# Rank, router and the third norm's transposes move from a ring of two PSUM banks into scores banks

## The chip, the cores and the metric

The kernel runs on one core of one Trainium2 chip. The metric is the device time of one execution in microseconds (us); the median of three runs of the kernel before is 564.46 us (564.24 to 565.05). TensorE is called PE here (PEld are its weight loads), VectorE DVE, ScalarE ACT, GpSimd POOL, SyncE SP.

## The reference, cut to what matters

Input x is (8, 256, 256), a context of the same shape, 16 heads of 64, 4 experts with 1024 hidden units.

```
x1 = layernorm(x);  xn = layernorm(x1) * gamma + beta
q = xn @ w_q;  k, v = split(ctx @ w_kv)
attn = softmax((q/8) k^T) per head;  a = (attn v) @ w_out + b_out
x = x + a * tanh(gate)
z = layernorm(x)                                   # the "third norm"
expert = argmax(z @ Wr + br)                       # the router, one expert per row
x = x + (relu(z @ We1[expert] + be1[expert]) @ We2[expert] + be2[expert])
```

Products whose errors could change an argmax are made of three fp32r products (high by high, high by low, low by high parts), so each value is split into a `_hi` and a `_lo` tile.

## The kernel before, in words

The work has two phases. **Attention** goes over the 8 batches ("blocks", b = 0 to 7), each in 4 steps (gq = 0 to 3) of four heads; n = 4b + gq counts the 32 steps. Then the rows, sorted by expert in DRAM by their rank, go through the **expert phase** in 19 tiles of 128 rows. Each engine runs a program written out by hand (`body`), in order; semaphores join them.

One attention step on PE (L1228 onward, `body`): the next step's first q and k pair (`project_qk(n+1, 0)`), a job of the step (out projection, v projection), the transposes of the probabilities of heads 0 and 1 (`transpose_p`), `project_qk(n+1, 1)`, another job, the transposes of heads 2 and 3, the next step's scores in two halves (`scores(n+1, 0)` fills scores banks 0 and 1, `scores(n+1, 1)` banks 2 and 3), then `attend(n)`. Meanwhile DVE takes the scores' maxima (L797), ACT the exponentials head by head (L590), DVE inverts the sums, POOL scales the probabilities (L489) and PE transposes them, ACT copies them back (L598).

PSUM has 8 banks: four for scores (`s_ps`), two for transposes and attention output (`t_ps`), and two, `m_ps`, that all other PE results share as a **ring**. The lists PRE to AFTER (L232 to 240) number these results as jobs; job jb goes to bank jb % 2, PE raises `m_done` when it is written, DVE raises `m_free` when it has emptied it, and PE starts job jb when `m_free` shows that jobs up to jb - 2 are emptied. The change concerns three of them, all of which serve block b - 1 or b - 2 while block b is computed:

- "tf" (gq = 2, after "v1b"): four 128x128 transposes of the third norm's output `xf`; DVE copies the bank to `xt_f` (`xf_evacuate`, L835). Seven in the attention phase.
- "lg" (gq = 3, after "v0b"; in the last block ahead of the step's first `transpose_p`): the router, 8 matmuls with `xt_f` as weights (L1199); DVE adds the bias (`logits`, L839) and finds the expert (`choose`, L845 to 851). Seven.
- "rk0" (gq = 0, after "out0"): the rank within the expert, 4 matmuls (L1206, L1207); DVE copies it (`ranks`, L856). Six. A seventh, of batch 6, goes to scores bank 0 in the last step already, and batch 7's three jobs come after the attention phase in the ring.

DVE frees ring banks in the order of the jobs. In a step with gq = 2 its order is: `qk_low(n+1, 1)` (L792), `x_low` (L766), the copy of v1b (L777), `xf_evacuate`. In a step with gq = 3: `qk_low(n+1, 1)`, the copy of v0b, `logits`, `choose`.

Of the kernel before, what the change touches and what calls it, by code (L numbers as in the profile page):

```python
# [9 lines left out]
ALU = mybir.AluOpType  # L10
# [3 lines left out]
B, S, D = 8, 256, 256  # L14
# [24 lines left out]
def attention_and_routed_ffn(nc, x, ctx, gamma, beta, w_q, w_kv, w_out, b_out, gate,  # L39
# [3 lines left out]
    with es:  # L43
# [145 lines left out]
        oh_done, ol_done = sem("oh_done"), sem("ol_done")  # L189

        m_done, m_free = sem("m_done"), sem("m_free")
        rk6_done = sem("rk6_done")

        var_done, rstd_done, xn_done = sem("var_done"), sem("rstd_done"), sem("xn_done")
# [28 lines left out]
        def wait(eng, s, value):  # L223

            if not (isinstance(value, int) and value <= 0):
# [5 lines left out]

        PRE = ("pc", "px", "v0a", "qa", "qb", "v0b")  # L232
        FIRST = ("qa0", "qb0", "pc", "qa1", "qb1", "px", "qa2", "v1a", "qb2", "v1b", "qa3", "v0a", "qb3", "v0b")
        SECOND = ("qa0", "out0", "qb0", "pc", "qa1", "out1", "qb1", "px", "qa2", "v1a", "qb2", "v1b", "tf",
                  "qa3", "v0a", "qb3", "v0b", "lg")
        JOBS = ("qa0", "out0", "rk0", "qb0", "pc", "qa1", "out1", "qb1", "px", "qa2", "v1a", "qb2", "v1b", "tf",
                "qa3", "v0a", "qb3", "v0b", "lg")
        LAST = ("qa0", "out0", "rk0", "qb0", "qa1", "out1", "qb1", "qa2", "v1a", "qb2", "v1b", "tf", "lg")
        AFTER = ("out0", "out1", "tf", "lg", "rk")
        LISTS = [PRE, FIRST, SECOND] + [JOBS] * (B - 3) + [LAST, AFTER]  # L240

# [7 lines left out]

        def bank_of(jb):  # L250
            return m_ps[jb % 2]

        def wq_ap(w, dc, hp):
            c = (CQ + 2 * dc) * CH + hp * P
# [453 lines left out]
        def _(dve):  # L708
# [120 lines left out]

            by_expert = lambda tl: tl[:, :].rearrange("p (t e) -> p t e", e=E)  # L830

            def xf_evacuate(jb, split):
                dve.wait_ge(xt_done, split)
                dve.wait_ge(m_done, jb + 1)
                v.tensor_copy(xt_f[:, :], bank_of(jb)[:, :]).then_inc(m_free, 1)  # L835

            def logits(jb):
                dve.wait_ge(m_done, jb + 1)
                v.tensor_tensor(by_expert(lgb), bank_of(jb)[:, 0:TB * E].rearrange("p (t e) -> p t e", e=E),  # L839
                                br_c[:, :].unsqueeze(1).broadcast_to((P, TB, E)), ALU.add).then_inc(m_free, 1)  # L840

            def choose(jb):

                dve.wait_ge(m_free, jb + 1)
                link(v.tensor_reduce(best[:, :], by_expert(lgb), AX.X, ALU.max))  # L845
                link(v.tensor_tensor(by_expert(eq), by_expert(lgb),
                                     best[:, :].unsqueeze(2).broadcast_to((P, TB, E)), ALU.is_ge))
                weights = e_w[:, :].unsqueeze(1).broadcast_to((P, TB, E))
                link(v.tensor_tensor(by_expert(score), by_expert(eq), weights, ALU.mult))
                link(v.tensor_reduce(top[:, :], by_expert(score), AX.X, ALU.max))  # L850
                v.tensor_tensor(by_expert(hot), weights, top[:, :].unsqueeze(2).broadcast_to((P, TB, E)),
                                ALU.is_equal).then_inc(hot_done, 1)

            def ranks(jb):
                dve.wait_ge(m_done, jb + 1)
                v.tensor_copy(rkc[:, :], bank_of(jb)[:, 0:2 * TB * E]).then_inc(m_free, 1)  # L856

            def places(b):

# [41 lines left out]
            def body(b, gq, p, n, first, last):  # L901
                if n > 0:
                    maxima(n, 0)
                    maxima(n, 1)
                    maxima(n, 2)
                    inverse_sums(n, 0)
                    maxima(n, 3)
                    inverse_sums(n, 1)
                    out_low(n - 1)
                if gq == 0 and not last:  # L910
                    norm_a(b + 1)
                inverse_sums(n, 2)
                if n + 1 < NQ:
                    qk_low(n + 1, 0)
                inverse_sums(n, 3)
                if gq < 2 and not first:
                    residual(b - 1, gq, job(b, f"out{gq}"))
                if gq == 0 and b >= 2:
                    ranks(job(b, "rk0"))
                if gq == 2:  # L920
                    v_evacuate(job(b, "v1a"), 1, 0)
                if gq == 3 and not last:
                    v_evacuate(job(b, "v0a"), 0, 0)

                if gq == 1 and not last:
                    norm_b(b + 1)
                if gq == 2 and not first:
                    ffn_norm_b(b - 1)
                if gq == (1 if last else 3) and b >= 2:
                    dve.wait_ge(m_free, job(b, "rk0") + 1)  # L930
                    places(b - 2)
                if n + 1 < NQ:
                    qk_low(n + 1, 1)
                if first:
                    split_lo(OUT[gq])

                if gq == 0 and not last:
                    ctx_low(b + 1, job(b, "pc"), 1 - p)
                if gq == 1 and not last:
                    x_affine(b + 1, job(b, "px"))  # L940
                if gq == 1 and not first:
                    ffn_norm_a(b - 1, job(b, "out1"))
                if gq == 2:
                    if not last:
                        x_low(b + 1, 1 - p)
                    v_evacuate(job(b, "v1b"), 1, 1)
                    if not first:
                        xf_evacuate(job(b, "tf"), B if last else b + 2)
                        ffn_columns(b - 1)
                if gq == 3:  # L950
                    if not last:
                        v_evacuate(job(b, "v0b"), 0, 1)
                    if not first:
                        logits(job(b, "lg"))
                        choose(job(b, "lg"))

            quads(body)

# [27 lines left out]
            ffn_norm_b(B - 1)  # L986
            ffn_columns(B - 1)
            w1_low(6, 7)
            xf_evacuate(job(B, "tf"), B)
            w1_low(7, 9)  # L990
            logits(job(B, "lg"))
            choose(job(B, "lg"))
            w1_low(9, 11)
            ranks(job(B, "rk"))
            dve.wait_ge(m_free, job(B, "rk") + 1)
            places(B - 1)

# [105 lines left out]
        def _(pe):  # L1103
# [28 lines left out]
            def transposes(jb, src):  # L1132

                wait(pe, m_free, jb - 1)
                for t in range(TB):
                    for c in range(DC):
                        last = nc.tensor.transpose(bank_of(jb)[:, c * S + t * P:c * S + (t + 1) * P],  # L1137
                                                   src[:, t * D + c * P:t * D + (c + 1) * P], ident[:, :])
                last.then_inc(m_done, 1)

            def scores(n, k):

                pe.wait_ge(m_free, qk_job(n, k) + 1)
                slot = 2 * (n % 2) + k
                parts = ((qk_hi_sb, qk_hi_sb), (qk_hi_sb, qk_lo_sb), (qk_lo_sb, qk_hi_sb))
                for t in range(TB):
                    for i, (qw, kw) in enumerate(parts):
                        for j in range(2):
                            last = mm(s_ps[2 * k + j][:, t * S:(t + 1) * S], q_of(qw, slot, j, t), k_of(kw, slot, j),  # L1149
                                      start=(i == 0), stop=(i == 2))  # L1150
                            if t == TB - 1 and i == 2:
                                last.then_inc(s_done, 1)
# [37 lines left out]
                wait(pe, m_free, jb - 1)  # L1190
                project_out_pairs(jb, t, p, 0, HP).then_inc(m_done, 1)

            def router(b):

                jb = job(b, "lg")
                pe.wait_ge(m_free, max(jb - 1, job(b, "tf") + 1))
                for t in range(TB):
                    for c in range(DC):
                        last = mm(bank_of(jb)[:, t * E:(t + 1) * E], xt_f[:, c * S + t * P:c * S + (t + 1) * P],  # L1199
                                  wr_c[:, c * E:(c + 1) * E], start=(c == 0), stop=(c == DC - 1))  # L1200
                last.then_inc(m_done, 1)

            def rank(b, bank):

# [21 lines left out]
            def body(b, gq, p, n, first, last):  # L1226
# [13 lines left out]
                        pe.wait_ge(wlo_done, split_before(OUT))  # L1240
                    project_out(job(b, "out0"), 0, 1 - p)
                if gq == 0 and b >= 2:
                    pe.wait_ge(m_free, job(b, "rk0") - 1)
                    rank(b - 2, bank_of(job(b, "rk0"))).then_inc(m_done, 1)
                if gq == 1 and not first:
                    project_out(job(b, "out1"), 1, 1 - p)
                if gq == 2:
                    project_v(job(b, "v1a"), 1, 0, p)
                if gq == 3 and not last:
                    project_v(job(b, "v0a"), 0, 0, 1 - p)  # L1250
                if gq == 3 and last:
                    router(b)
                transpose_p(n, 0)
                transpose_p(n, 1)
                if more:
# [7 lines left out]
                if gq == 2:  # L1263
                    project_v(job(b, "v1b"), 1, 1, p)
                    if not first:
                        pe.wait_ge(xf_done, b)
                        transposes(job(b, "tf"), xf[:, :])
                if gq == 3 and not last:
                    project_v(job(b, "v0b"), 0, 1, 1 - p)
                    if not first:  # L1270
                        router(b)
                transpose_p(n, 2)
                transpose_p(n, 3)
                if more:
# [19 lines left out]

            pe.wait_ge(xf_done, B)
            transposes(job(B, "tf"), xf[:, :])
            router(B)
            pe.wait_ge(m_free, job(B, "rk") - 1)
            rank(B - 1, bank_of(job(B, "rk"))).then_inc(m_done, 1)

# [94 lines left out]
```

## Time and profile before

| | before |
|---|---|
| median of three runs | 564.46 us |
| the profiled execution: time, span | 566.87 us, 565.2 us |
| PE busy | 522.0 us, 92% |
| DVE, ACT, POOL busy | 64%, 54%, 38% |
| mean granted PE clock | 0.970 of 2.4 GHz |
| share of the chain of waits that ended last | PE 88%, DVE 5%, ACT 2%, DMA 2% |

An engine's busy time is the time covered by its instructions. Matmuls are pipelined: each takes longer than the distance to the next one's start, so for PE the distances between starts say more than durations. A matmul of 256 columns starts 0.12 us after the one before it, one of 512 columns is followed after 0.23 us, one of 128 columns or a transpose after 0.11 us.

### The profile page before, as it was taken

Reading aid. Unit: us, or ns where it says so; the run is one execution under the profiler, and the core shown is the slowest. Engines: PE = TensorE matmul, PEld = TensorE weight load, DVE = VectorE, ACT = ScalarE, POOL = GpSimd, SP = SyncE. Lnnn points to the kernel's source line nnn. Section 1 sums busy time; section 2 is a strip of 40 time slices with the busy share of each in tenths; the row PEclk is TensorE's granted clock in tenths of the full one; section 3 lists DMA queues with packets and bytes.
Section 4 is the critical chain, followed back from the end, with each engine's and each line's share of the span. In section 5 each row is a group of like instructions: output and inputs, shape, how many; then the busy total and the mean of one; then the engine's idle time right before and its main releaser. Section 6 shows DMA issues by size and latency. Waiting matters only on the chain.

```text
span 565.2 us, 11689 instructions
## 1 busy us (share of the span) xinstructions
PE 522.0 (92%) x4202; PEld 455.8 (81%) x4202; DVE 363.4 (64%) x879; ACT 304.8 (54%) x865; POOL 212.2 (38%) x260
## 2 busy tenths in 40 slices
PE   2899999999999999999999999999617999999995
PEld 2678898888888789888888988987516999999994
DVE  3887657656756874776676587466799455555552
ACT  4777666676656766666675666767541111111220
POOL 1254443254352445344445334544220222222331
PEclk9999999999999999999999999998857999999998
DMA  8600061000000000000000000007940011111100
GB/s 271 221 22 1 1 248 69 1 21 0 2 20 21 1 20 20 1 16 25 2 1 20 1 2 21 29 1 249 298 135 11 30 39 39 34 46 39 39 20 16
DMA packets 20566, 29.00 MB, mean 51 GB/s; under 512 B 2335, under 2 KB 17056, under 8 KB 20384
## 3 DMA queue, kind: packets, MB, share of 16 engines
q1 hardware_dynamic: 13488, 14.09, 8.4%
q10 hardware_dynamic: 5344, 9.96, 4.9%
q0 software_dynamic: 1680, 4.22, 2.1%
q8 instruction: 35, 0.57, 0.4%
q14 instruction: 19, 0.16, 0.1%
HBM read 22.06 MB, written 6.60 MB: 51 GB/s over the span
## 4 chain that ended last, share of the span: by engine, by line
PE 88%; DVE 5%; ACT 2%; DMA 2%; issue 1%; POOL 1%; SPq 0%; POOLq 0%; DVEq 0%; ACTq 0%
PE bank L1110 18%; PE bank L1111 17%; PE bank L1112 17%; PE bank L1176 10%; PE bank L1163 10%; PE bank L1149 9%; PE bank L1330 3%; PE bank L1137 2%; PE bank L1199 1%; ACT p_sb L590 1%; DVE w_lo L962 1%; DMA w_lo<-in_w_kv 1%; PE bank L1310 1%; DVE w_lo L745 1%; DMA expert_rows<-stage,pos_i 0%
## 5 line engine op out<-in xcount | busy, mean ns | idle before, releaser
L489 POOL TENSOR_TENSOR p_sb<-p_sb,inv_sum 128x512 f32<-128x512 f32 x128 | 131.7, 1043 | 166.8 <-DVE inv_sum L803 166.8
L590 ACT ACTIVATE p_sb<-bank,neg_max 128x256 f32<-128x256 f32 x256 | 118.9, 478 | 33.4 <-DVE neg_max L797 33.4
L598 ACT ACTIVATE pt_sb<-bank 128x512 f32<-128x512 f32 x128 | 70.2, 605 | 63.1 <-PE bank L1163 62.9
L797 DVE TENSOR_REDUCE neg_max<-bank 128x2 f32<-128x512 f32 x128 | 81.3, 679 | 11.2 <-PE bank L1149 11.2
L792 DVE TENSOR_TENSOR qk_lo_sb<-bank,qk_hi_sb 128x512 fp32r<-128x512 f32 x64 | 44.1, 689 | 57.5 <-ACT qk_hi_sb L585 57.5
L699 ACT ACTIVATE h1t_hi<-bank 128x512 fp32r<-128x512 f32 x38 | 20.7, 596 | 104.9 <-PE bank L1330 104.9
L1163 PE MATMUL bank<-ident,p_sb 128*128 128x128 f32 x512 | 68.0, 276 | 3.3 <-POOL p_sb L489 1.5
L1163 PEld LDWEIGHTS bank<-ident,p_sb 128*128 128x128 f32 x512 | 58.9, 143 | 6.8 <-POOL p_sb L489 4.0
L1176 PE MATMUL bank<-pt_sb,v_sb 128*64 128x256 f32 x512 | 62.3, 385 | 0.0
L590 ACT ACTIVATION_READ_ACCUMULATOR p_sb<-bank,neg_max 128x1 f32 x256 | 53.9, 210 | 0.0
L548 POOL DMA_INDIRECT out_x<-y_sb,idx x19 | 19.1, 1004 | 88.8 <-DVE y_sb L1069 88.8
L585 ACT ACTIVATE qk_hi_sb<-bank 128x512 fp32r<-128x512 f32 x64 | 38.6, 604 | 24.1 <-PE bank L1112 21.7
L1176 PEld LDWEIGHTS bank<-pt_sb,v_sb 128*64 128x64 f32 x512 | 33.9, 136 | 18.0
L1110 PE MATMUL bank<-w_hi,h1t_hi 128*128 x152 | 43.1, 284 | 1.1 <-DVE h1t_lo L1053 1.1
L1111 PE MATMUL bank<-w_lo,h1t_hi 128*128 x152 | 43.0, 283 | 0.0
L1112 PE MATMUL bank<-w_hi,h1t_lo 128*128 x152 | 42.9, 282 | 0.0
L1110 PE MATMUL bank<-xt_hi,w_hi 128*128 128x256 f32 x128 | 42.2, 330 | 0.1
L1149 PE MATMUL bank<-qk_hi_sb 64*128 64x256 f32 x256 | 39.6, 305 | 1.3 <-DVE qk_lo_sb L792 1.3
L1110 PE MATMUL bank<-wo_hi,o_hi 128*128 128x256 f32 x128 | 37.3, 291 | 0.0
L1111 PE MATMUL bank<-wo_lo,o_hi 128*128 128x256 f32 x128 | 36.6, 286 | 0.0
L1112 PE MATMUL bank<-wo_hi,o_lo 128*128 128x256 f32 x128 | 36.5, 285 | 0.0
L1111 PE MATMUL bank<-xt_lo,w_hi 128*128 128x256 f32 x128 | 36.3, 283 | 0.0
(145 smaller groups left out, 1351.5 us busy)
## 6 DMA issues: line engine op xcount, KB each, us to landing
w_lo<-in_we ACTq DMA_DIRECT2D x4, 1024.0 KB, 9.3
w_lo<-in_we ACTq DMA_DIRECT2D x1, 4096.0 KB, 22.8
xg<-expert_rows SPq DMA_DIRECT2D x19, 129.5 KB, 2.1
c_in<-in_ctx SPq DMA_DIRECT2D x8, 256.0 KB, 2.7
expert_rows<-xn SPq DMA_DIRECT2D x5, 388.5 KB, 10.0
x_all<-in_x SPq DMA_DIRECT2D x1, 1792.0 KB, 10.5
w_lo<-in_w_kv SPq DMA_DIRECT2D x3, 512.0 KB, 6.9
x_all<-in_be ACTq DMA_DIRECT2D x1, 1536.0 KB, 7.8
```

The lines of the kernel that those rows point to most:

```text
L489: g.tensor_tensor(pv, pv, rs, ALU.mult).then_inc(norm_done, 1)
L585: a.activation(qk_pair(qk_hi_sb, 2 * (n % 2) + k), bank_of(jb)[:, :], ACT.Copy).then_inc(qk_hi, 1)
L590: last = a.activation(p_sb[:, (h * TB + t) * S:(h * TB + t + 1) * S], s_ps[h][:, t * S:(t + 1) * S], ACT.Exp, bias=neg_max[:, h * TB + t:h ...
L598: a.activation(pt_sb[:, h * TB * S:(h + 1) * TB * S], t_ps[h % 2][:, :], ACT.Copy).then_inc(pt_done, 1)
L792: v.tensor_tensor(qk_pair(qk_lo_sb, slot), bank_of(qk_job(n, k))[:, :], qk_pair(qk_hi_sb, slot).bitcast(F32), ALU.subtract).then_inc(m_fre ...
L797: v.tensor_reduce(neg_max[:, h * TB:(h + 1) * TB], s_ps[h][:, :].rearrange("p (t k) -> p t k", t=TB), AX.X, ALU.max, negate=True).then_inc ...
L1110: mm(outp, lh, rh, start=first and k == 0, stop=False)
L1111: mm(outp, lh, rl, start=False, stop=False)
L1112: last = mm(outp, ll, rh, start=False, stop=final and k == n - 1)
L1149: last = mm(s_ps[2 * k + j][:, t * S:(t + 1) * S], q_of(qw, slot, j, t), k_of(kw, slot, j), start=(i == 0), stop=(i == 2))
L1163: last = nc.tensor.transpose(t_ps[h % 2][:, kt * S + t * P:kt * S + (t + 1) * P], p_sb[:, c:c + P], ident[:, :])
L1176: last = mm(o_ps[half(j), k * S:(k + 1) * S], v_sb[:, c:c + DH], pt_sb[:, ((2 * k + j) * TB + kt) * S:((2 * k + j) * TB + kt + 1) * S], st ...
```

## The change

The three jobs leave the lists of the ring in the attention phase. They write to scores banks 2 (rank) and 3 (transposes, router), with two semaphores of their own, `side_done` and `side_free`. Each now waits on PE until the exponentials that read this bank are done, and the second half of the next scores waits until DVE has emptied the bank. The router of the last block moves from before the transposes of heads 0 and 1 to behind them. The three jobs of batch 7 stay in the ring.

```diff
-        SECOND = (..., "v1b", "tf", "qa3", "v0a", "qb3", "v0b", "lg")
+        SECOND = (..., "v1b", "qa3", "v0a", "qb3", "v0b")
...  JOBS loses "rk0", "tf", "lg" (19 jobs to 16), LAST too (13 to 10)
+        STEP_OF = {"rk0": 0, "tf": 2, "lg": 3}
+        SIDE = [(b, name) for b in range(B) for name in ("rk0", "tf", "lg") if b >= (2 if name == "rk0" else 1)]
+        def side(b, name):
+            return s_ps[2 if name == "rk0" else 3], side_done, side_free, SIDE.index((b, name))
+        def sides_before_scores(n):
+            b, gq = divmod(n - 1, 4)
+            return sum((c, STEP_OF[name]) <= (b, gq) for c, name in SIDE)
...
             def scores(n, k):
                 pe.wait_ge(m_free, qk_job(n, k) + 1)
+                if k == 1 and n > 0:
+                    wait(pe, side_free, sides_before_scores(n))
...
                 if gq == 0 and b >= 2:
-                    pe.wait_ge(m_free, job(b, "rk0") - 1)
-                    rank(b - 2, bank_of(job(b, "rk0"))).then_inc(m_done, 1)
+                    pe.wait_ge(exp_done, 4 * n + 3)
+                    rank(b - 2, side(b, "rk0")[0]).then_inc(side_done, 1)
...
-                if gq == 3 and last:
-                    router(b)
                 transpose_p(n, 0)
                 transpose_p(n, 1)
...
                         pe.wait_ge(xf_done, b)
-                        transposes(job(b, "tf"), xf[:, :])
+                        pe.wait_ge(exp_done, 4 * n + 4)
+                        transposes_into(side(b, "tf")[0], xf[:, :]).then_inc(side_done, 1)
                 if gq == 3 and not last:
                     project_v(job(b, "v0b"), 0, 1, 1 - p)
-                    if not first:
-                        router(b)
+                if gq == 3 and not first:
+                    pe.wait_ge(exp_done, 4 * n + 4)
+                    pe.wait_ge(side_free, side(b, "tf")[3] + 1)
+                    router(side(b, "lg"))
                 transpose_p(n, 2)
                 transpose_p(n, 3)
...
-                pe.wait_ge(m_free, max(jb - 1, job(b, "tf") + 1))      (in router)
...  on DVE, xf_evacuate, logits, choose and ranks take the bank and the semaphores as an argument
```

## Rows read from the trace of the kernel before

**Rows 1.** Busy time in stretches: us, engines' busy time (count), granted clock, DMA.

```profile
67.00:387.50 320.50, 319.50 (x2795) 277.29 (x2794) 213.87 (x550) 209.98 (x631) 141.16 (x153) 1.00 0.08 26
390.90:394.40 3.50, 3.50 (x18) 3.13 (x17) 2.27 (x6) 3.39 (x8) 2.73 (x3) 0.51 1.07 381
394.40:404.50 10.10, 7.18 (x60) 6.15 (x59) 6.37 (x22) 6.72 (x13) 1.05 (x4) 1.00 1.09 372
404.60:421.40 16.80, 4.01 (x17) 3.48 (x17) 14.09 (x54) 8.42 (x16) 4.92 (x8) 0.50 0.66 158
```

**Rows 2.** Weight loads by line, 67 to 387 us: busy, mean ns | idle before, releaser.

```profile
L1199 PEld LDWEIGHTS bank<-wr_c,xt_f 128*128 128x128 f32 x48 | 5.8, 191 | 2.7 <-DVE qk_lo_sb L792 2.7
L1137 PEld LDWEIGHTS bank<-ident,xf 128*128 128x128 f32 x28 | 2.9, 140 | 3.6 <-issue 3.6
L1206 PEld LDWEIGHTS bank<-hot,upper 128*128 128x128 f32 x12 | 1.8, 190 | 0.0
```

**Rows 3.** Timeline of PE, a gq = 2 step: start us, us, instruction, [idle before].

```profile
235.67 0.39 PE L1112 MATMUL bank<-w_hi,ct_lo 128*128 128x512 f32 x1
235.90 1.03 PE L1163 MATMUL bank<-ident,p_sb 128*128 128x128 f32 x8
...
239.45 0.39 PE L1112 MATMUL bank<-w_hi,ct_lo 128*128 128x512 f32 x1
239.96 0.63 PE L1137 MATMUL bank<-ident,xf 128*128 128x128 f32 x4
240.43 1.04 PE L1163 MATMUL bank<-ident,p_sb 128*128 128x128 f32 x8
...
242.21 0.28 PE L1149 MATMUL bank<-qk_hi_sb 64*128 64x256 f32 x2
```

**Rows 4.** Timeline of DVE beside it, and at the router one step later.

```profile
239.12 0.69 DVE L792 TENSOR_TENSOR qk_lo_sb<-bank,qk_hi_sb 128x512 fp32r<-128x512 f32 x1 [0.43 <-ACT qk_hi_sb L585]
...
240.93 0.68 DVE L835 COPY xt_f<-bank 128x512 f32<-128x512 f32 x1
...
252.79 0.17 DVE L839 TENSOR_TENSOR lgb<-bank,br_c 128x8 f32<-128x8 f32 x1 [0.39 <-PE bank L1199]
```

**Rows 5.** Timeline of PE at rank's and the context's transposes, gq = 0.

```profile
261.58 0.28 PE L1206 MATMUL bank<-hot,upper 128*128 128x8 f32 x2
...
264.29 0.60 PE L1137 MATMUL bank<-ident,c_in 128*128 128x128 f32 x4
264.73 1.04 PE L1163 MATMUL bank<-ident,p_sb 128*128 128x128 f32 x8
```

**Rows 6.** Timeline of PE at the router, gq = 3.

```profile
251.29 0.39 PE L1112 MATMUL bank<-w_hi,ct_lo 128*128 128x512 f32 x1
251.70 1.05 PE L1199 MATMUL bank<-wr_c,xt_f 128*128 128x4 f32 x8
```

**Rows 7.** Timeline of ACT: the last exponential's end in three steps.

```profile
236.64 0.26 ACT L590 ACTIVATION_READ_ACCUMULATOR p_sb<-bank,neg_max 128x1 f32 x1
...
258.53 0.21 ACT L590 ACTIVATION_READ_ACCUMULATOR p_sb<-bank,neg_max 128x1 f32 x1
...
389.81 0.23 ACT L590 ACTIVATION_READ_ACCUMULATOR p_sb<-bank,neg_max 128x1 f32 x1
```

**Rows 8.** Timeline of POOL: the fourth head's scaling in the gq = 2 step.

```profile
237.17 1.04 POOL L489 TENSOR_TENSOR p_sb<-p_sb,inv_sum 128x512 f32<-128x512 f32 x1 [0.36 <-DVE inv_sum L803]
```

**Rows 9.** Timeline of PE in the last step, n = 31.

```profile
389.09 1.06 PE L1163 MATMUL bank<-ident,p_sb 128*128 128x128 f32 x8 [0.54 <-DVE o_lo L810]
390.68 1.94 PE L1163 MATMUL bank<-ident,p_sb 128*128 128x128 f32 x8 [0.52 <-ACT pt_sb L598]
392.27 0.56 PE L1110 MATMUL bank<-wo_hi,o_hi 128*128 128x256 f32 x1
```

**Rows 10.** Timeline of DVE in the last step: from the logits to the choice.

```profile
390.16 0.15 DVE L839 TENSOR_TENSOR lgb<-bank,br_c 128x8 f32<-128x8 f32 x1
...
391.90 0.17 DVE L851 TENSOR_TENSOR hot<-e_w,top 128x8 f32<-128x8 f32 x1
```

More of the change, by code:

```diff
@@ L191, in attention_and_routed_ffn @@
         m_done, m_free = sem("m_done"), sem("m_free")
+        side_done, side_free = sem("side_done"), sem("side_free")
         rk6_done = sem("rk6_done")
@@ L233, in attention_and_routed_ffn @@
         FIRST = ("qa0", "qb0", "pc", "qa1", "qb1", "px", "qa2", "v1a", "qb2", "v1b", "qa3", "v0a", "qb3", "v0b")
[L234 to L238, printed above, removed]
+        SECOND = ("qa0", "out0", "qb0", "pc", "qa1", "out1", "qb1", "px", "qa2", "v1a", "qb2", "v1b",
+                  "qa3", "v0a", "qb3", "v0b")
+        JOBS = ("qa0", "out0", "qb0", "pc", "qa1", "out1", "qb1", "px", "qa2", "v1a", "qb2", "v1b",
+                "qa3", "v0a", "qb3", "v0b")
+        LAST = ("qa0", "out0", "qb0", "qa1", "out1", "qb1", "qa2", "v1a", "qb2", "v1b")
         AFTER = ("out0", "out1", "tf", "lg", "rk")
@@ L251, in bank_of, with ring @@
             return m_ps[jb % 2]
+        STEP_OF = {"rk0": 0, "tf": 2, "lg": 3}
+        SIDE = [(b, name) for b in range(B) for name in ("rk0", "tf", "lg") if b >= (2 if name == "rk0" else 1)]
+        def side(b, name):
+            return s_ps[2 if name == "rk0" else 3], side_done, side_free, SIDE.index((b, name))
+        def ring(b, name):
+            jb = job(b, name)
+            return bank_of(jb), m_done, m_free, jb
+        def sides_before_scores(n):
+            b, gq = divmod(n - 1, 4)
+            return sum((c, STEP_OF[name]) <= (b, gq) for c, name in SIDE)
         def wq_ap(w, dc, hp):
@@ L830, in _, with xf_evacuate, logits, choose @@
             by_expert = lambda tl: tl[:, :].rearrange("p (t e) -> p t e", e=E)
-            def xf_evacuate(jb, split):
+            def xf_evacuate(site, split):
+                bank, done, freed, c = site
                 dve.wait_ge(xt_done, split)
[L834 to L844, printed above, removed]
+                dve.wait_ge(done, c + 1)
+                v.tensor_copy(xt_f[:, :], bank[:, :]).then_inc(freed, 1)
+            def logits(site):
+                bank, done, freed, c = site
+                dve.wait_ge(done, c + 1)
+                v.tensor_tensor(by_expert(lgb), bank[:, 0:TB * E].rearrange("p (t e) -> p t e", e=E),
+                                br_c[:, :].unsqueeze(1).broadcast_to((P, TB, E)), ALU.add).then_inc(freed, 1)
+            def choose(site):
+                dve.wait_ge(site[2], site[3] + 1)
                 link(v.tensor_reduce(best[:, :], by_expert(lgb), AX.X, ALU.max))
@@ L852, in choose, with ranks @@
                                 ALU.is_equal).then_inc(hot_done, 1)
-            def ranks(jb):
-                dve.wait_ge(m_done, jb + 1)
-                v.tensor_copy(rkc[:, :], bank_of(jb)[:, 0:2 * TB * E]).then_inc(m_free, 1)
+            def ranks(site):
+                bank, done, freed, c = site
+                dve.wait_ge(done, c + 1)
+                v.tensor_copy(rkc[:, :], bank[:, 0:2 * TB * E]).then_inc(freed, 1)
             def places(b):
@@ L918, in body @@
                 if gq == 0 and b >= 2:
-                    ranks(job(b, "rk0"))
+                    ranks(side(b, "rk0"))
                 if gq == 2:
@@ L929, in body @@
                 if gq == (1 if last else 3) and b >= 2:
-                    dve.wait_ge(m_free, job(b, "rk0") + 1)
+                    dve.wait_ge(side_free, side(b, "rk0")[3] + 1)
                     places(b - 2)
@@ L947, in body @@
                     if not first:
-                        xf_evacuate(job(b, "tf"), B if last else b + 2)
+                        xf_evacuate(side(b, "tf"), B if last else b + 2)
                         ffn_columns(b - 1)
@@ L953, in body @@
                     if not first:
-                        logits(job(b, "lg"))
-                        choose(job(b, "lg"))
+                        logits(side(b, "lg"))
+                        choose(side(b, "lg"))
             quads(body)
@@ L988, in _ @@
             w1_low(6, 7)
-            xf_evacuate(job(B, "tf"), B)
+            xf_evacuate(ring(B, "tf"), B)
             w1_low(7, 9)
-            logits(job(B, "lg"))
-            choose(job(B, "lg"))
+            logits(ring(B, "lg"))
+            choose(ring(B, "lg"))
             w1_low(9, 11)
-            ranks(job(B, "rk"))
+            ranks(ring(B, "rk"))
             dve.wait_ge(m_free, job(B, "rk") + 1)
@@ L1134, in transposes, with transposes_into @@
                 wait(pe, m_free, jb - 1)
+                transposes_into(bank_of(jb), src).then_inc(m_done, 1)
+            def transposes_into(bank, src):
                 for t in range(TB):
                     for c in range(DC):
-                        last = nc.tensor.transpose(bank_of(jb)[:, c * S + t * P:c * S + (t + 1) * P],
+                        last = nc.tensor.transpose(bank[:, c * S + t * P:c * S + (t + 1) * P],
                                                    src[:, t * D + c * P:t * D + (c + 1) * P], ident[:, :])
-                last.then_inc(m_done, 1)
+                return last
             def scores(n, k):
                 pe.wait_ge(m_free, qk_job(n, k) + 1)
+                if k == 1 and n > 0:
+                    wait(pe, side_free, sides_before_scores(n))
                 slot = 2 * (n % 2) + k
@@ L1191, in project_out, with router @@
                 project_out_pairs(jb, t, p, 0, HP).then_inc(m_done, 1)
-            def router(b):
-                jb = job(b, "lg")
-                pe.wait_ge(m_free, max(jb - 1, job(b, "tf") + 1))
+            def router(site):
+                bank, done, freed, i = site
                 for t in range(TB):
                     for c in range(DC):
-                        last = mm(bank_of(jb)[:, t * E:(t + 1) * E], xt_f[:, c * S + t * P:c * S + (t + 1) * P],
+                        last = mm(bank[:, t * E:(t + 1) * E], xt_f[:, c * S + t * P:c * S + (t + 1) * P],
                                   wr_c[:, c * E:(c + 1) * E], start=(c == 0), stop=(c == DC - 1))
-                last.then_inc(m_done, 1)
+                last.then_inc(done, 1)
             def rank(b, bank):
@@ L1296, in _ @@
             transposes(job(B, "tf"), xf[:, :])
-            router(B)
+            pe.wait_ge(m_free, job(B, "tf") + 1)
+            router(ring(B, "lg"))
             pe.wait_ge(m_free, job(B, "rk") - 1)
```

## The prediction

> **What bounds the kernel now.** I read the table of stretches first. From 67 to 387.5 us, the steady blocks of the attention phase, PE is busy 319.50 of 320.50 us at granted clock 1.00 (2.4 GHz), while DVE and ACT are busy two thirds of the time and POOL less than half [rows 1]. So only what PE itself issues, or a place where it issues nothing, moves the time there; and since matmuls overlap, such a place needn't show as idle time. So next I read the weight loads by line. Those of the third norm's transposes sat idle 3.6 us ahead of 7 groups of four, those of the router 2.7 us ahead of 6 groups of eight, and the router's are put down to DVE's `qk_lo_sb`, which frees a ring bank; rank's, six times in the same ring, show 0.0 [rows 2]. So two of the three moved jobs stall PE and the third doesn't. The timelines give the sizes.
>
> **The transposes "tf".** Where nothing is late, a 512-column matmul is followed 0.23 us later: 235.67 to 235.90 [rows 3]. Ahead of tf the same kind of matmul is followed after 239.96 - 239.45 = 0.51 us, and the four transposes then take 0.47 us to the next group [rows 3], where the context's four take 264.73 - 264.29 = 0.44 [rows 5]. So 0.28 + 0.03 = 0.31 us are lost. The cause stands on DVE: `qk_low` ends at 239.12 + 0.69 = 239.81, and tf starts 0.15 us later [rows 3, 4]. tf's bank is that of "qb2", two jobs back in the ring, and this copy frees it. Moved to scores bank 3, tf waits for the fourth head's exponentials, which ended at 236.64 + 0.26 = 236.90 [rows 7], 2.8 us ahead of the 239.68 at which PE now could start. The stall goes, 7 times: 7 x 0.31 = 2.17 us.
>
> What is late next? The transposes of heads 2 and 3 move up to 240.12; POOL's scaling that they need ended at 237.17 + 1.04 = 238.21 [rows 8]. Then comes the added wait: the second half of the scores, at 242.21 [rows 3], must find scores bank 3 emptied. It moves up by 0.31 to 241.90. DVE's copy ends at 240.93 + 0.68 = 241.61 [rows 4]; it isn't pulled ahead, since it stands behind `qk_low` and two other copies on its queue, none of which starts sooner. With the 0.15 us from the end of a DVE instruction to PE's start seen above, PE may go on at 241.76. That leaves 0.14 us. I take no loss; both ends are kept: 0 to 0.31 us in each of the six blocks before the last (the last has no `x_low` on DVE's queue), 1.9 us together.
>
> **The router "lg".** It starts 251.70 - 251.29 = 0.41 us after the last 512-column matmul instead of 0.23 [rows 3, 6], again behind `qk_low` [rows 2]: 0.18 us, 6 times, 1.1 us. Its exponentials are done as early as in the step before. The scores' second half has to wait for the logits: those end at 252.96 [rows 4], and end sooner if the router does, whereas from the transposes to that half it takes 242.21 - 240.43 = 1.78 us [rows 3]. No wait arises.
>
> **Rank "rk0".** It lost nothing in the ring [rows 2]. It starts at 261.58 [rows 5]; the third head's exponentials that it must wait for from now on ended by 258.74 [rows 7]. Nothing queued behind it is held. The ring jobs after each of the three wait for one fewer predecessor, and none of them gets a new one. Cost: 0.
>
> **The second wait ahead of the scores.** 25 calls (n = 7 to 31) get one more wait on PE. The four transposes of rows 5 are followed by a group that waits on two semaphores (`norm_done` and `pt_done`), 0.44 us = 4 x 0.11 later, so without a gap; I take 0. The upper bound is one slot of a 256-column matmul, 0.12 us, for each: 3.0 us. The Trainium skill, page "Perfetto Trace Analysis", section "Identifying Dependency Chains", says that for an instruction waiting on several engines separate event-semaphore instructions may be put in front of it, which speaks against the change. Rows 5 agree so far as such a satisfied wait, if it is there, takes no time from PE.
>
> **The last step (n = 31).** Here the code moves. Before, the router filled PE's pause ahead of the transposes at 389.09, which waited for `o_lo`; then PE paused another 0.52 us ahead of 390.68 [rows 9]. After, the router must wait for the fourth exponential's end at 389.81 + 0.23 = 390.04 [rows 7], so it starts at about 390.19 and takes 8 x 0.11 = 0.9 us, to 391.09. The transposes of heads 2 and 3 start 0.41 us later than at 390.68. The clock was at 1.2 GHz from 390.9 to 394.4 [rows 1], so the eight take 1.7 us (0.21 each) and the out projection starts at about 392.87 instead of 392.27 [rows 9]. The 0.6 us of work that moves behind 394.4 runs at 2.4 GHz there: cost 0.3 us. DVE's logits move from 390.16 to about 391.4, the choice is ready 391.90 + 0.17 - 390.16 = 1.9 us later [rows 10], at 393.3; PE's last rank in scores bank 0 stands behind 12 projection matmuls and comes after 394. So that is hidden. If the clock didn't fall, about 1.2 us would be gained instead; if it stayed low for as long again, 1.7 us more would be lost.
>
> **Sum.** -2.17 - 1.1 + 0.3 = -3.0 us. Everything after the attention phase follows its end and moves with it. The profiled execution took 566.87 us (span 565.2, 1.7 around it); by its own time the kernel comes to 563.9. It lies 2.4 us above the median, which I put down to no term of the sum; carried to the median, 564.46 - 3.0 = 561.5 us.
>
> **The rivals.**
> 1. The copy of tf is late. The second half of the scores then waits in six blocks, and up to 1.9 us come back: 563.4 us. For it: only 0.14 us of room. Against: the copy's queue is fixed by `qk_low`, which doesn't move.
> 2. The added wait costs a slot. 25 x 0.12 = 3.0 us: 564.5 us, no change. For it: 25 times a wait in the middle of a dense run. Against: rows 5.
> 3. Slower: the last step keeps the clock down. PE will pause in one piece from about 389.09 - 0.54 - 1.05 = 387.5 [rows 6, 9] to 389.09, and do only transposes and a 4-column router. If 1.2 GHz held on through the 7.18 us of PE work of 394.4 to 404.5 [rows 1] it would cost 7.2 us: 564.46 - 3.0 + 7.2 = 568.7 us. It decides from 6.0 us of further low clock on, where the 3.0 us are used up. Against: before, the clock came back within 3.5 us of dense work [rows 1]. The Trainium skill, page "TensorE: Matmul & The Clock Gate", section "A second HAM failure mode: psum-queue depth-cycling", holds that small pauses between groups of matmuls can make the clock swing. The trace agrees for the last step, where it fell, and not for the blocks, where it stayed at 1.00 through 13 such stalls.
> 4. The clock doesn't fall there at all: the 0.3 us cost turns into a gain of 1.2: 560.0 us.
> 5. The gaps weren't the ring's: then the wait only gets another name, and the time is rival 2's. The 0.15 us from `qk_low` to tf speak against it.
>
> **How the numbers follow.** Forecast 0.70; rival 1 0.08; rivals 2 and 5 together 0.08; rival 3 0.04; rival 4 0.10. The range goes from rival 4 to rival 1, 560.0 to 563.4 us. A measurement here can tell about 0.2% (1.1 us) from no change, so faster means under 563.3. Rival 1's full price lies on that line, and I count it half: faster 0.70 + 0.10 + 0.04 = 0.84, same 0.08 + 0.04 = 0.12, slower 0.04.
>
> **What would show it.** Right: from the last v1b matmul to tf, and from v0b to the router, 0.23 us instead of 0.51 and 0.41; the stretch of the steady blocks shorter by 3.3 us; no gap between the halves of the scores. Wrong: a wait on `xt_f` ahead of the scores' second half (rival 1), a step of 0.2 us or more instead of 0.12 between those halves in all steps (rival 2), a granted clock of 0.50 past the out projection (rival 3), or the same gaps with a new releaser (rival 5).

## The result, and the profile after

The change is faster: 562.16 us median (560.41 to 564.69, 22 runs) against 565.25 us of the kernel before in the runs taken beside it (563.89 to 566.78, 22 runs). The ratio is 0.9945, 95% interval 0.9932 to 0.9958, so 3.1 us less (2.4 to 3.8).

The table of stretches of the kernel after answers to [rows 1]: us, busy time of PE, PEld, DVE, ACT, POOL (count), granted clock, DMA share and GB/s. The stretches are the steady blocks, and the low clock behind the attention phase, which the kernel before has too [rows 1].

```profile
67.00:383.80 316.80, 316.34 (x2791) 277.95 (x2790) 213.60 (x551) 210.09 (x631) 141.22 (x153) 1.00 0.08 27
401.10:421.50 20.40, 7.50 (x24) 6.15 (x25) 17.53 (x57) 9.19 (x18) 4.74 (x7) 0.50 0.49 127
```

The weight loads by line, 67 to 384 us, answer to [rows 2]: busy, mean ns | idle before.

```profile
L1223 PEld LDWEIGHTS bank<-wr_c,xt_f 128*128 128x128 f32 x48 | 6.3, 191 | 0.5
L1161 PEld LDWEIGHTS bank<-ident,xf 128*128 128x128 f32 x28 | 3.5, 140 | 0.9
L1230 PEld LDWEIGHTS bank<-hot,upper 128*128 128x128 f32 x12 | 1.8, 190 | 0.0
```

The idle time ahead of the router's loads fell from 2.7 to 0.5 us and that of tf's from 3.6 to 0.9. Rank had none before and has none now. The timeline of PE at tf and at the router, of the same block as in [rows 3] and [rows 6]:

```profile
237.25 0.39 PE L1132 MATMUL bank<-w_hi,ct_lo 128*128 128x512 f32 x1
237.48 0.60 PE L1161 MATMUL bank<-ident,xf 128*128 128x128 f32 x4
237.92 1.04 PE L1189 MATMUL bank<-ident,p_sb 128*128 128x128 f32 x8
...
239.58 0.28 PE L1175 MATMUL bank<-qk_hi_sb,qk_lo_sb 64*128 64x256 f32 x2
239.70 0.28 PE L1175 MATMUL bank<-qk_hi_sb 64*128 64x256 f32 x2
...
248.79 0.39 PE L1132 MATMUL bank<-w_hi,ct_lo 128*128 128x512 f32 x1
249.02 0.95 PE L1223 MATMUL bank<-wr_c,xt_f 128*128 128x4 f32 x8
249.83 1.07 PE L1189 MATMUL bank<-ident,p_sb 128*128 128x128 f32 x8
```

Both groups start 0.23 us after the v projection (0.51 and 0.41 before), and the second half of the scores follows the first at the normal 0.12 us (239.58 to 239.70): the new wait doesn't hold it. DVE's copy of tf, which that half has to wait for, in the kernel after:

```profile
238.73 0.68 DVE L853 COPY xt_f<-bank 128x512 f32<-128x512 f32 x1
```

It ends at 239.41; with 0.15 us to PE's start that is 239.56, 0.14 us ahead of 239.70, the margin of the prediction. Tf's loss went as expected, 0.51 + 0.47 - 0.23 - 0.44 = 0.31 us. The router's is larger: before, 251.70 - 251.29 = 0.41 us to its start and 252.62 - 251.70 = 0.92 us more to the next group; now 0.23 and 249.83 - 249.02 = 0.81. That is 0.29 us per block, not 0.18. The group behind the router in the kernel before:

```profile
252.62 1.07 PE L1163 MATMUL bank<-ident,p_sb 128*128 128x128 f32 x8
```

The timelines of the weight loads say why, first the kernel before, then the kernel after:

```profile
251.70 0.97 PEld L1199 LDWEIGHTS bank<-wr_c,xt_f 128*128 128x128 f32 x8 [0.46 <-DVE qk_lo_sb L792]
```

```profile
248.79 1.08 PEld L1223 LDWEIGHTS bank<-wr_c,xt_f 128*128 128x128 f32 x8
```

Before, the first weight load started at 251.70, together with the first matmul, since it stood behind the wait too. After, it starts at 248.79, 0.23 us ahead of the first matmul at 249.02, under the last v projection. Matmul by matmul the difference stands at the start: before, the second matmul followed the first after 0.14 us (251.70, 251.84), after, 0.02 us (249.02, 249.04); all later ones follow at 0.11 to 0.12 us in both. So the stalled router lost its gap of 0.18 us and then about 0.1 us more, because its first weights were not there.

The rest of the profiled execution: its span is 559.7 us, 5.4 less than in the profiled one before. In three stretches (columns as above), the first from the 7th attention product (`attend`) to the 31st, the second on to the last out projection of the attention phase, the third to the end; first the kernel before, then after:

```profile
99.45:385.62 286.17, 285.29 (x2490) 247.38 (x2488) 190.60 (x495) 187.36 (x562) 126.77 (x136) 1.00 0.03 11
385.62:401.31 15.69, 14.63 (x110) 12.35 (x108) 10.73 (x32) 13.59 (x36) 6.26 (x6) 0.89 1.02 358
401.31:565.15 163.84, 136.84 (x893) 123.10 (x891) 95.61 (x208) 36.23 (x77) 41.53 (x66) 0.91 0.18 51
```

```profile
98.71:381.39 282.68, 282.68 (x2490) 248.40 (x2488) 190.51 (x496) 187.40 (x562) 126.75 (x136) 1.00 0.04 12
381.39:395.80 14.41, 12.89 (x110) 10.91 (x108) 9.92 (x32) 13.47 (x36) 6.61 (x6) 1.00 1.00 352
395.80:559.71 163.91, 134.78 (x893) 120.52 (x891) 96.79 (x208) 36.48 (x77) 41.65 (x66) 0.92 0.18 53
```

The first stretch holds six tf and six routers and lost 3.49 us. The second lost 1.28, but there the clock did not fall to 1.2 GHz this time (1.00 against 0.89). The third is equal. Of the 0.74 us that the 7th attention product comes earlier, 0.29 is the first tf; the rest is there ahead of the first moved job, and two executions of one kernel differ at that place by 0.2 to 0.4 us. In the experiments below, "steady stretch" is the first of these.

### The profile page after: what moved, and what is told of

It reads as the page before. It is cut to its first block, busy times and chain, and to the rows that moved or that the text cites. A ratio compares the mean times of both kernels' runs of the same rounds, so it can differ in the third digit from the quotient of the medians.

```text
span 559.7 us, 11721 instructions
## 1 busy us (share of the span) xinstructions
PE 515.5 (92%) x4202; PEld 453.0 (81%) x4202; DVE 363.7 (65%) x879; ACT 304.9 (54%) x865; POOL 212.7 (38%) x260
## 4 chain that ended last, share of the span: by engine, by line
PE 82%; DVE 6%; DMA 5%; ACT 2%; issue 1%; POOL 1%; SPq 1%; POOLq 0%; DVEq 0%; ACTq 0%
PE bank L1130 17%; PE bank L1131 16%; PE bank L1132 16%; PE bank L1202 10%; PE bank L1189 9%; PE bank L1175 9%; PE bank L1356 2%; PE bank L1161 2%; DMA xg<-expert_rows 2%; DMA expert_rows<-stage,pos_i 2%; DVE w_lo L982 2%; ACT p_sb L607 1%; PE bank L1223 1%; DMA w_lo<-in_w_kv 1%; DMA out_x<-y_sb,idx 1%
## 5 line engine op out<-in xcount | busy, mean ns | idle before, releaser
L1132 PE MATMUL bank<-xt_hi,w_lo 128*128 128x256 f32 x128 | 36.3, 283 | 0.0
L1130 PE MATMUL bank<-ct_hi,w_hi 128*128 128x256 f32 x128 | 36.2, 283 | 0.0
```

Of the source, the lines that this page charges most:

```text
L1130: mm(outp, lh, rh, start=first and k == 0, stop=False)
L1132: last = mm(outp, ll, rh, start=False, stop=final and k == n - 1)
```

## The experiments

Theory: each of the two stalls is PE's wait for the DVE copy that frees the ring's bank; whatever covers that wait takes it away, each by itself, and the rest of the change costs nothing. Rivals: the three must leave together; the gain is the last step's clock; the added waits or the late copy of tf give part of it back.

**One part alone.** Only tf in a scores bank:

```diff
-        SIDE = [(b, name) for b in range(B) for name in ("rk0", "tf", "lg") if b >= (2 if name == "rk0" else 1)]
+        SIDE = [(b, name) for b in range(B) for name in ("tf",) if b >= 1]
...  "lg" and "rk0" back in the lists and their calls on ring(b, ...); the last block's router at its old place
```

> Only the third norm's transposes leave the ring; router and rank stay in it, the last block's router at its old place. If each stall is its own (my theory): the distance from the last v1b matmul to tf is 0.23 us, tf to the next group 0.44, the router keeps its 0.41 us, and the time is 7 x 0.306 = 2.1 us under the kernel before. If the gain needs all three jobs out of the ring (rival), tf's gap stays near 0.5 us or the same time reappears ahead of a later group, and the kernel is within 0.5 us of before. If the gain came mostly from the last step's clock (rival), this kernel, whose last step is the old one, gains under 1 us.

Only the router in a scores bank (the same with `("lg",)`; "tf" and "rk0" back in the ring, the last block's router as in the change):

> Only the router leaves the ring (its last use moved as in the change); tf and rank stay in it. My theory: the router starts 0.23 us after the last v0b matmul and is followed 0.81 us later, 0.294 us less per block, six times, 1.76 us; tf keeps its 0.51 us; with the changed last step (0 to 0.6 us lost) the time is 1.2 to 1.8 us under before. My prediction's size of 0.18 us per router would give 0.5 to 1.1 us. Rival (all three needed): no gain.

The steady stretches, tf alone and the router alone:

```profile
99.11:383.55 284.44, 284.27 (x2490) 247.94 (x2489) 190.41 (x496) 187.37 (x562) 126.67 (x136) 1.00 0.04 12
```

```profile
99.41:383.86 284.45, 283.74 (x2491) 247.89 (x2489) 190.59 (x496) 187.37 (x562) 126.65 (x136) 1.00 0.04 12
```

286.17 - 284.44 = 1.73 us for tf, 286.17 - 284.45 = 1.72 us for the router; together 3.45 of the change's 3.49. In this stretch the stalls are independent, and the router's is as large as tf's (0.29 us each per block): the weight loads of the router idled 2.7 us in the first kernel and 0.5 in the second. Rank, alone in neither, has nothing left to give. The timed runs don't follow: tf alone 564.23 us (ratio 0.9985, 0.996 to 1.001), the router alone 564.87 us (1.0001, 0.9981 to 1.0021), where 1.2 to 1.8 us less were expected. So both were run again.

> The kernel with tf alone moved, once more. Its trace gained 1.73 us from the 7th to the 31st attention product and 2.0 us in all steady blocks, its timed runs only 1.1 us, with a wide interval. If the missing microsecond is spread between executions (my theory), the ratio comes nearer to 0.9965; if the partial ring costs something outside the steady blocks (rival), it stays at 0.998 or above and the stretch from the last out projection to the end is longer than the 162.5 to 164.1 us of the other kernels.

> The kernel with the router alone moved, once more. Its trace gained 1.73 us from the 7th to the 31st attention product, its timed runs nothing. If that is spread between executions (my theory), the ratio comes nearer to 0.997; if the partial ring costs something outside the steady blocks (rival), it stays near 1.000 and the stretch from the last out projection to the end stays at 164.5 us or more.

Tf alone: 563.31 us, ratio 0.9971 (0.9953 to 0.9989); steady stretch 284.44 again, 164.1 us from the last out projection to the end. The router alone: 564.53 us, 0.9993 (0.9974 to 1.0013); 284.49 and 165.5 us. The steady stretch repeats to 0.05 us; what varies lies behind it, and for the router alone the rival's signs stand (165.5 us, 0.9993). So its 1.7 us are shown in the trace and not in the time, and the two parts timed alone don't add up to the 3.1 us of the change. More on this below.

**The order instead of the banks.** The kernel before, with the two groups issued one group later:

```diff
-                    if not first:
-                        pe.wait_ge(xf_done, b)
-                        transposes(job(b, "tf"), xf[:, :])
                 if gq == 3 and not last:
                     project_v(job(b, "v0b"), 0, 1, 1 - p)
-                    if not first:
-                        router(b)
                 transpose_p(n, 2)
+                if gq == 2 and not first:
+                    pe.wait_ge(xf_done, b)
+                    transposes(job(b, "tf"), xf[:, :])
+                if gq == 3 and not last and not first:
+                    router(b)
```

> The kernel before with all jobs in the ring, but tf and the router (not the last block's) are issued one group later, behind the transposes of head 2, 0.44 us later. If the loss was only the wait for the copy that frees the ring's bank (my theory), that wait is covered: both gaps go to their normal 0.11 to 0.13 us behind transposes, and the steady blocks gain the same 2.1 + 1.8 = 3.9 us as the change without any other bank. Rival (the scores banks are what matters): the later copies on DVE make the next scores or maxima late and under half of it is gained.

> The kernel before with only the order changed, once more, to have more runs beside the change. My theory: the same steady stretch as the change (282.6 us), so a ratio within 0.002 of the change's 0.994. Rival: it is really faster than the change, 0.992 again.

Its steady stretch, and PE around tf:

```profile
99.31:381.95 282.64, 282.64 (x2490) 248.14 (x2489) 190.50 (x496) 188.57 (x562) 126.56 (x136) 1.00 0.04 12
```

```profile
238.07 0.60 PE L1163 MATMUL bank<-ident,p_sb 128*128 128x128 f32 x4
238.51 0.60 PE L1137 MATMUL bank<-ident,xf 128*128 128x128 f32 x4
238.94 0.60 PE L1163 MATMUL bank<-ident,p_sb 128*128 128x128 f32 x4
```

282.64 us, as the change, with every job still in the ring: four transposes of 0.11 us cover the 0.28 us for which the bank was late. That shows the cause: it was the moment at which the ring's bank was asked for, not the number of banks. The time was 561.23 us (0.9923, 0.9897 to 0.9949) and, again, 559.71 us (0.9905, 0.988 to 0.993): the lowest medians of this study. The second time the rival came and not the theory: faster than the change, with the same steady stretch (282.65).

**The last step.** The change with the last block's router back at its old place (in the ring):

```diff
+                if gq == 3 and last:
+                    pe.wait_ge(m_free, job(b, "lg") - 1)
+                    pe.wait_ge(side_free, side(b, "tf")[3] + 1)
+                    router(ring(b, "lg"))
                 transpose_p(n, 0)
                 transpose_p(n, 1)
...  "lg" of the last block back in LAST and out of SIDE; its later call and its DVE work follow
```

> The change, but the last block's router stays in the ring and at its old place ahead of the transposes of heads 0 and 1, in PE's pause. My theory: in the last step the router no longer stands between the transposes of heads 1 and 2, where it cost 0.3 to 0.6 us at equal clock, so the time is 0.3 to 0.6 us under the change, the steady blocks identical. Rival (the place doesn't matter, since the transposes of heads 2 and 3 wait for POOL and ACT anyway): within 0.2 us of the change. Other rival: the earlier router leaves PE two pauses and the clock falls in that step more often: up to 1.3 us over the change.

It took 562.9 us (0.9949, 0.9928 to 0.997), and from the 31st attention product to the last out projection 14.39 us against 14.41 of the change: in this stretch it is the first rival, the place doesn't matter at full clock. The medians, 562.9 and 562.2 us, can't tell 0.2 us: single runs of this kernel go from 559.4 to 564.2. The change's last step shows it:

```profile
384.86 1.06 PE L1189 MATMUL bank<-ident,p_sb 128*128 128x128 f32 x8 [1.52 <-DVE o_lo L827]
385.86 1.06 PE L1223 MATMUL bank<-wr_c,xt_f 128*128 128x4 f32 x8
386.78 1.15 PE L1189 MATMUL bank<-ident,p_sb 128*128 128x128 f32 x8
387.69 0.36 PE L1130 MATMUL bank<-wo_hi,o_hi 128*128 128x256 f32 x1
```

```profile
385.18 2.04 POOL L506 TENSOR_TENSOR p_sb<-p_sb,inv_sum 128x512 f32<-128x512 f32 x2 [0.27 <-DVE inv_sum L820]
```

The router sits between the transposes and delays those of head 2; but those of head 3 wait for POOL until 387.22 in any case, and PE goes on at 387.69. Then both kernels ran once more, for the clock.

> The kernel before once more, unchanged. From the 31st attention product to the last out projection its profiled execution took 15.7 us with the clock at 1.2 GHz for 3.4 us of it; four other profiled kernels took 14.4 us at 2.4 GHz, two of them with the same last step. If that fall belongs to the one execution (my theory), it is 14.4 us here; if it belongs to the kernel before (rival: the change took it away), 15.7 us.

> The change once more, unchanged, to compare with the kernel that only alters the order, on one chip: steady stretch 282.7 us from the 7th to the 31st attention product, the time 0.6% under before.

The second stretch of the kernel before again, and of the change again:

```profile
385.48:399.88 14.40, 13.14 (x110) 10.98 (x108) 10.34 (x31) 13.48 (x36) 6.26 (x6) 1.00 1.00 347
```

```profile
381.74:397.68 15.94, 14.42 (x109) 12.55 (x108) 10.06 (x32) 13.70 (x36) 6.28 (x6) 0.89 1.02 357
```

This time the kernel before kept its clock and the change lost it. So the fall comes with either kernel, in some executions. Compared at equal clock, the moved router costs 14.41 - 14.40 = 0.01 us at 2.4 GHz and 15.94 - 15.69 = 0.25 us in the two executions where the clock was low for about 3.4 us. Of the seven profiles of this study with the router at its old place one has a fall there, of the seven with the moved router two. The second of these is in the kernel with the late copy below, whose last step is that of the change; there the clock stayed at 1.2 GHz about twice as long and the stretch took 17.46 us:

```profile
381.91:399.37 17.46, 15.95 (x109) 13.91 (x108) 10.05 (x32) 13.68 (x36) 6.42 (x6) 0.80 1.02 353
```

One of seven and two of seven do not tell whether the moved router makes a fall more likely or longer. The change again took 562.12 us (0.9938, 0.9918 to 0.9958).

**The added waits, doubled and more.**

```diff
                     wait(pe, side_free, sides_before_scores(n))
+                    pe.wait_ge(exp_done, 4 * n - 4)
+                    pe.wait_ge(norm_done, 4 * n - 4)
```

> The change, with two more waits, long satisfied, ahead of the second half of each step's scores (n = 1 to 31, 62 waits more). My theory: a satisfied wait takes no time from PE; the distance between the two halves stays 0.12 us in all steps and from the 7th to the 31st attention product the time stays 282.7 us. Rival 2 of the prediction: each wait costs up to a slot of 0.12 us, so up to 0.24 us more in each of the 24 steps there, 5.8 us.

```profile
98.83:381.50 282.67, 282.67 (x2490) 248.39 (x2488) 190.51 (x496) 187.39 (x562) 126.66 (x136) 1.00 0.04 12
```

282.67 us with 62 more waits, 282.68 without. A wait that is satisfied in time costs nothing here. Rival 2 is out. The one execution took 560.46 us.

**The copy of tf, later.**

```diff
-                        xf_evacuate(side(b, "tf"), B if last else b + 2)
                         ffn_columns(b - 1)
+                        xf_evacuate(side(b, "tf"), B if last else b + 2)
```

> The change, with DVE's copy of tf behind the three small copies of statistics that it stood ahead of, so that scores bank 3 is free about 0.20 us later. By the margin of 0.14 us in the prediction the second half of the scores waits 0.06 us more in each of the six blocks with x_low. If the margin is already used up (the scores step with tf took 1.628 us in the change and 1.617 before), the whole 0.20 us shows: 1.82 us, and 1.0 us more from the 7th to the 31st attention product (5 such blocks whole, the last block has no x_low).

DVE's copy, and PE at the scores' second half (239.85):

```profile
239.02 0.68 DVE L853 COPY xt_f<-bank 128x512 f32<-128x512 f32 x1
```

```profile
239.67 0.28 PE L1175 MATMUL bank<-qk_hi_sb,qk_lo_sb 64*128 64x256 f32 x2
239.85 0.39 PE L1175 MATMUL bank<-qk_hi_sb 64*128 64x256 f32 x2
240.04 0.31 PE L1175 MATMUL bank<-qk_lo_sb,qk_hi_sb 64*128 64x256 f32 x2
```

The copy ends at 239.70 and PE starts 0.15 us later, the same 0.15 as between `qk_low` and tf in the kernel before. Without the wait it would have started at 239.79; so it is 0.06 us late, just what a margin of 0.14 us leaves of 0.20. But the scores lost more: the second pair of matmuls follows after 0.19 instead of 0.12 us. The steady stretch is 283.45, 0.77 us longer, 0.15 for each of its five such blocks. Both expectations missed, the one in size, the other in kind: the margin was there, and the stall cost 0.06 us plus about 0.1. This is read as at the router, as weights that weren't loaded ahead: their load starts at 239.82, 0.03 us ahead of the matmul at 239.85, where the change has it at 239.59, 0.11 us ahead of 239.70. The one execution took 565.42 us, as long as the kernel before beside it (565.56); its last step, with the low clock, is 3.05 us longer than the change's at full clock.

**Both at once.** The change with the other kernel's order, in the last block too:

> The change with the order of the other kernel too: tf and the router in scores bank 3 and behind the transposes of head 2. The steady stretch has nothing left to gain, so from the 7th to the 31st attention product it is 282.6 to 282.7 us as in both. The order alone timed at 0.9905 to 0.9923 of before and the change at 0.994. If those 0.2 to 0.4% belong to the order, this kernel comes to 0.992 or less; if they belong to keeping the three jobs in the ring (or to what else differs in that program), it stays at 0.994; if they are spread between executions, either may come.

The steady stretch is 282.70 us, but the time 563.8 us (0.998, 0.9959 to 1.000), outside all the outcomes that were named. So with equal steady stretches three programs took 560 to 561 us (order), 562 us (change) and 564 us (both). A part of this is the last step: in both, the router stands ahead of the transposes of head 3 and these start at 387.88, 0.5 us after POOL's scaling ended (387.38); the stretch takes 14.83 us instead of 14.4 at full clock. The rest lies behind the last out projection: 162.6 us for the order (both profiles), 163.9 and 162.5 for the change, 164.9 for both. Two things vary in that phase. DVE waits for row loads of the expert tiles, to a changing amount; the change's first profile, then the order's second (us in total, times, longest):

```profile
DVE xfg L1082 <- DMA xg<-expert_rows: 5.2, 7, 1.8
```

```profile
DVE xfg L1062 <- DMA xg<-expert_rows: 0.2, 1, 0.2
```

And the clock falls a second time in that phase, to 1.2 GHz for about 3.4 us in these two profiles (from 428.3 and 430.2 us on) and for 6.8 us in that of both (428.75 to 435.55, PE busy 6.25). No instruction of that phase differs between the three, only the counts that its waits ask for. The kernel before had 1.9 and 4.5 us of the DVE wait in its two profiles, which took the same 163.9 us there, and the change again had 4.1 with 162.5 us; so the wait changes from one execution to the next, and alone it doesn't set the length of the phase. Why the programs differ there stays open.

## Why the prediction was right, and where not

- **The sum**, -3.0 us, was met: 3.1 us, interval 2.4 to 3.8, and 562.2 lies in the range. The mechanism was right: PE waited for the DVE copy that frees the ring's bank, and both gaps went to 0.23 us. That the sum came out to 0.1 us is partly luck: the steady blocks gave 3.49 + 0.29 = 3.8 us where it has 3.27, the last step cost 0 to 0.25 us where it has 0.3, and 0.5 to 0.7 us of this gain don't appear in the time.
- **Tf**: 0.31 us at the group itself, seven times, as worked out. The steady stretch gained 1.73 / 6 = 0.29 us per tf; the scores of that step then take 1.63 us instead of 1.62.
- **The router is the step that missed.** The term 0.18 us was mis-sized; it measured 0.29. It counted the gap ahead of the first matmul and not the loss inside the group, though for tf the same comparison with an unstalled group (the context's transposes) had been made. For the router no unstalled group stood in the trace, and no end was kept for that. Six times 0.11 are 0.66 us; tf gave back 0.14 us of it, 7 x 0.02, which leaves the 0.5 us that the sum is short.
- **Rank and the second wait**: 0, shown by the weight loads and by 62 further waits (282.67 against 282.68 us). The Trainium skill, page "Perfetto Trace Analysis", section "Identifying Dependency Chains", says that event-semaphore instructions may be put in front of an instruction that waits on several engines. No trace here shows whether that happened; if it did, it took no time from PE.
- **The margin of 0.14 us** for the scores' second half held (239.56 against 239.70); the copy that came 0.20 us later made PE 0.06 us late. The price of missing it was not the lateness alone: 0.15 us.
- **The last step**: the sum there has a slip, 391.09 + 1.7 is 392.79 and not 392.87, so its cost is 0.26 and not 0.3 us. That fits an execution in which the clock falls for about 3.4 us (0.25 measured). Without the fall it is 0: the prediction let the transposes of heads 2 and 3 both stand ready behind the router, but those of head 3 wait for POOL. The gain of 1.2 us of rival 4 is no property of the change, since the kernel before has it too in other executions. To read the clock of one profile as the kernel's was the error.
- **Rival 3**, a longer low clock, did not come in the change's two profiles (granted clock 1.00 and 0.89 in the second stretch). It came in a mild form in one execution with the same last step, 17.46 us at 0.80. The Trainium skill, page "TensorE: Matmul & The Clock Gate", section "A second HAM failure mode: psum-queue depth-cycling", tells of a kernel whose small pauses between groups of matmuls make the clock swing. The runs agree so far as the clock fell in the last step, with its pauses, in 3 of 14 profiles, and never in the steady stretches with the blocks' stalls; they don't show what decides it.
- That 3.8 us in the steady blocks came out as 3.1 in the time is not settled. The last step's 0 to 0.25 us doesn't fill the gap; the interval reaches 3.8, and the expert phase varies by more than the difference (162.5 to 165.5 us). Longer or more frequent falls of the clock in the last step are another candidate; against them, the kernel with the router at its old place was not faster than the change (0.9949 against 0.9945).

## What to carry to other kernels

When a dense engine stalls on a shared ring, look first at the order: here four short transposes moved ahead of the waiting group were worth as much in the steady stretch as three jobs in banks of their own. Price a stalled matmul group from the start of the group before it to the start of the group after it, against an unstalled group of the same kind, so that the weights that could not be loaded ahead are in the price. And compare parts of a profile at equal clock, or profile the old kernel twice, before giving a change the clock's share.

## What the runs showed of the hardware that was not expected

- A stall of 0.06 us in a dense run of matmuls cost 0.15 us, and one of 0.18 us cost 0.29: about 0.1 us more than the gap, read here as weight loads that otherwise run under the matmul before. Tf's four transposes, whose loads are shorter (140 ns against 191), lost only 0.03 us on top of 0.28.
- From the end of a DVE copy to the start of the PE matmul that waited for it: 0.15 us at tf and at the late copy.
- The granted clock fell in the last attention step in some executions of the same program and not in others: 14.40 and 15.69 us for that stretch in two executions of the kernel before, 14.41 and 15.94 in two of the change, 17.46 in one of the kernel with the late copy.
